# A vision tower's patch projection, linear attention and expert layer on one core: a second weight queue, sigmoid scores, and helper steps put in another order

## The chip, the cores and the metric

The kernel runs on one core of one Trainium2 chip, as one program. The metric is the device time of one execution in microseconds (us). Engines are named as in the profile: PE (TensorE), DVE (VectorE), ACT (ScalarE), POOL (GpSimd) and SP (SyncE, which here only issues transfers).

## What is computed

The reference takes 32 images of 49 patches (1568 tokens, 768 values each), projects them to 256 channels, and adds an attention layer and an expert layer, each with a layer norm ahead. Cut to what matters:

```python
h = patches @ W.T + b                                     # [32, 49, 256]
n = layernorm(h)
xn = layer_norm(n) * gamma + beta                         # the attention's own norm and residual n
Q, K, V, gate = (xn @ W?.T + b? for each), silu on gate   # 16 heads of 64
S_t = alpha * S_(t-1) + k_t v_t ;  o_t = q_t S_t          # linear attention with a decay per key row
h = h + n + (o * gate) @ WO.T + bO
x = layernorm(h)
scores = sigmoid(x @ gate_w.T)                            # 32 experts in 8 groups
sc = scores + gate_bias; best 4 groups by the sum of their best two; best 8 experts of those
combine = 2.5 * scores of the 8 / their sum
h = h + sum_e combine_e * (silu(x @ Wg_e) * (x @ Wu_e)) @ Wd_e + two shared experts
```

## The kernel before, in words

The 1568 tokens are four blocks of 392 (`BLOCKS`, `BT`), each of four groups of 98 rows. Every product is done in three passes (`three_pass`, L545: low weights by high data, high by high, high by low), so each operand is split in a high part (a copy to fp32r, by ACT or POOL) and a low part (a subtraction, by DVE or POOL). PE's eight banks are handed round by semaphores; every engine has its program written out by hand, in the order in which it runs, and that order with the waits sets everything.

*Patch projection.* SP loads block 0's patches and the token weights in three pieces each, in turn (`load_patches`, L407), then block 1, the constants, and blocks 2 and 3 as their buffers come free. ACT makes high parts (`split_patch`, L1448), DVE and POOL low parts (L987, L1802), PE `patch_project` (L554), into banks 0 and 1 for even blocks, 6 and 7 for odd ones. `copy_h` (ACT, L1464) takes the result out, `turn_h` (PE, L593) turns it into token rows in bank pair 2 or, for block 3, 6 (`norm_bank`, L396). For blocks 0 and 1 DVE takes the statistics from the bank (`statistics`, L1070, `normalize`, L1089) and ACT makes the residual (`residual`, L1480); for blocks 2 and 3 `keep_h` (ACT, L1475) stores the rows first, and `late_terms` (DVE, L1106) does both blocks together. `turn_z` (PE, L599) turns the normalized rows back to channels, `affine` (ACT, L1513) makes the high part of xn and `attention_input` (POOL, L1811) its low part.

*Attention.* `project` (PE, L625) makes keys, queries, values and gates of one chunk of 128 channels and one block; DVE scales keys and queries by decay tables, PE's `score` (L648) and `mix_values` (L676) follow. One step takes 7.3 us of full PE; there are 32 (`turn`, L691). Beside them POOL splits the next chunk's weights (`split_rest`, L1784) and prepares sums of expert weights.

*Out-projection, second norm, routing.* Per block `out_project`, `turn_y`, DVE's `norm` (L1291), `turn_h2`, `turn_x3`, `route` (PE, L797) and `route_exp` (ACT, L1640: exp of minus the logits). DVE's `route_groups` (L1242) turns two blocks' exps into scores (add one, reciprocal), chooses groups; `route_experts` (L1274) chooses experts and makes the weights. `route_groups(0)` stands between norms 2 and 3. POOL's `add_sums` and `sums_low` (L1911) prepare sums of x3 for the experts.

*Experts.* Two shared experts over four blocks (`shared_up`, `shared_hidden` on DVE, `shared_down`, `add_shared`), then 16 pairs of experts (`half_pair`, L868 on PE, L1388 on DVE). PE's first half pair needs DVE's `shared_hidden(3)`; its last products need DVE's `second_ups` (L1365), which stands behind `route_experts(1)`. DVE's program there reads:

```python
            add_shared(0)
            shared_hidden(2)
            add_shared(1)
            route_groups(1)
            shared_hidden(3)
            add_shared(2)
            route_experts(1)
            pair_units(1, 1, first=True)
```

## Time and profile before

| | |
|---|---|
| median of 3 runs | 760.1 us (759.38 to 760.39) |
| the profiled execution's own time | 763.02 us |
| its span, first to last instruction | 761.2 us |
| PE busy | 735.0 us of the span (97%) |
| DVE, ACT, POOL busy | 562.0, 368.4, 366.6 us |
| PE in 0 to 71.68 us | busy 60.83 us, mean granted clock 0.95 |
| PE in 330 to 390 us | busy 51.38 us, mean granted clock 0.94 |
| PE in 71.68 to 330 us, and from 390 us on | busy 256.93 of 258.32, and 365.83 of 371.20 us |

### The profile page before, as it was taken

To read this page: it belongs to the slowest core of one execution; us is meant where nothing else is said; L and a number is where in the kernel's file an instruction comes from. 1 tells how busy PE (TensorE), PEld (TensorE's weight loads), DVE (VectorE), ACT (ScalarE), POOL (GpSimd) and SP (SyncE) were. 2 spreads that over 40 slices of the span, in tenths; PEclk is the share of its full clock that TensorE was granted. 3 is DMA by queue.
4 is the path that set the end of the run, shared out by engine and by line. 5 is a ranking of instruction groups with operands and counts; after the bars stand their busy time and mean duration, and the time that the engine had idled before them with its cause. 6 is when DMAs were issued, how large, how long until landed. Compare 5 with 4: busy or idle time off the path is not lost.

```text
span 761.2 us, 17345 instructions
## 1 busy us (share of the span) xinstructions
PE 735.0 (97%) x5776; PEld 715.5 (94%) x5776; DVE 562.0 (74%) x1393; ACT 368.4 (48%) x778; POOL 366.6 (48%) x360
## 2 busy tenths in 40 slices
PE   8888999999999999989899999999999999999997
PEld 7888999999999998979799999999999999999997
DVE  6886787777777773497977877778668777687776
ACT  5566322222212225857355556456565565655643
POOL 4516899946747417865624333333333334333332
PEclk9999999999999999999899999999999999999999
DMA  7500555544233301000244334443344444454322
GB/s 259 184 1 24 201 194 198 192 141 156 92 110 119 133 2 42 1 1 28 78 146 181 125 114 168 160 161 133 107 162 165 162 136 104 157 174 161 125 65 106
DMA packets 43729, 94.49 MB, mean 124 GB/s; under 512 B 4640, under 2 KB 22176, under 8 KB 43680
## 3 DMA queue, kind: packets, MB, share of 16 engines
...
## 4 chain that ended last, share of the span: by engine, by line
PE 87%; DVE 9%; ACT 2%; issue 1%; DMA 1%; SPq 0%; DVEq 0%; ACTq 0%
PE bank L548 15%; PE bank L549 14%; PE bank L550 14%; PE bank L895 10%; PE bank L897 10%; PE bank L896 10%; PE bank L656 4%; PE bank L684 3%; PE bank L661 3%; PE bank L643 2%; DVE moving_parts L987 1%; PE bank L589 1%; DMA gated_heads<-in_w_tok 1%; PE bank L581 1%; DVE work L1313 1%
## 5 line engine op out<-in xcount | busy, mean ns | idle before, releaser
L1958 POOL TENSOR_TENSOR gated_heads<-gated_heads,weights_tok_out 128x392 f32<-128x392 f32 x128 | 129.5, 1031 | 244.6 <-ACT gated_heads L1737 200.8
L1339 DVE TENSOR_TENSOR token_store<-bank,token_store 128x392 f32<-128x392 f32 x136 | 70.0, 556 | 82.3 <-PE bank L550 82.3
L1737 ACT ACTIVATE gated_heads<-bank 128x392 f32<-128x392 f32 x128 | 61.0, 512 | 104.3 <-PE bank L897 103.5
L548 PE MATMUL bank<-moving_parts,weights_tok_out 128*128 128x392 f32 x240 | 84.3, 351 | 2.7 <-DVE moving_parts L987 2.2
L1544 ACT ACTIVATE work<-bank,small 128x392 f32<-128x392 f32 x32 | 18.8, 589 | 121.1 <-DVE gated_heads L1187 118.9
L548 PE MATMUL bank<-xn_hi,weights_even 128*128 128x392 f32 x160 | 58.6, 366 | 4.4 <-DVE work L1296 2.9
L549 PE MATMUL bank<-xn_hi,weights_even 128*128 128x392 f32 x160 | 55.0, 344 | 0.0
L550 PE MATMUL bank<-xn_lo,weights_even 128*128 128x392 f32 x160 | 54.6, 341 | 0.0
L1705 ACT ACTIVATE bank<-bank 128x392 f32<-128x392 f32 x64 | 29.7, 481 | 42.0 <-PE bank L897 41.7
L548 PEld LDWEIGHTS bank<-moving_parts,weights_tok_out 128*128 128x128 f32 x240 | 45.6, 190 | 4.7 <-ACT weights_tok_out L1457 2.6
L550 PE MATMUL bank<-moving_parts,weights_even 128*128 128x392 f32 x144 | 49.2, 342 | 0.0
L549 PE MATMUL bank<-moving_parts,weights_even 128*128 128x392 f32 x144 | 49.0, 340 | 0.0
L1159 DVE SCALAR_TENSOR_TENSOR work<-bank,channel_params,powers_q 64x392 f32<-64x392 f32 x64 | 40.0, 625 | 9.8 <-PE bank L550 9.4
L548 PE MATMUL bank<-xn_hi,weights_odd 128*128 128x392 f32 x128 | 46.7, 365 | 0.0
L548 PE MATMUL bank<-moving_parts 128*128 128x392 f32 x128 | 43.8, 342 | 1.4 <-issue 1.4
L550 PE MATMUL bank<-moving_parts,weights_odd 128*128 128x392 f32 x128 | 43.7, 342 | 0.0
L549 PE MATMUL bank<-xn_hi,weights_odd 128*128 128x392 f32 x128 | 43.7, 341 | 0.0
L1168 DVE SCALAR_TENSOR_TENSOR work<-bank,channel_params,powers_q 64x64 f32<-64x64 f32 (+1 forms) x192 | 43.6, 283 | 0.0
L549 PE MATMUL bank<-moving_parts,weights_odd 128*128 128x392 f32 x128 | 43.5, 340 | 0.0
L550 PE MATMUL bank<-xn_lo,weights_odd 128*128 128x392 f32 x128 | 43.5, 340 | 0.0
L1147 DVE SCALAR_TENSOR_TENSOR work<-bank,channel_params,powers_k 128x64 f32<-128x64 f32 (+1 forms) x64 | 25.6, 462 | 22.2 <-PE bank L550 22.2
L1677 ACT ACTIVATE moving_parts<-gated_heads 128x392 fp32r<-128x392 f32 x72 | 34.2, 524 | 13.5 <-DVE gated_heads L1331 9.4
...
## 6 DMA issues: line engine op xcount, KB each, us to landing
weights_tok_out<-comb_dram SPq DMA_DIRECT2D x128, 196.0 KB, 3.4
...
```

Of the source, the lines that this page charges most:

```text
L548: pe.matmul(dst, wl, xh, start=first, stop=False)
L549: pe.matmul(dst, wh, xh, start=False, stop=False)
L550: mm = pe.matmul(dst, wh, xl, start=False, stop=last)
L895: pe.matmul(dst[:, 0:BT], wl, x[0], start=start, stop=True, skip_group_check=True)
L896: pe.matmul(dst[:, 0:BT], wh, x[0], start=False, stop=True, skip_group_check=True)
L897: return pe.matmul(dst[:, 0:BT], wh, x[1], start=False, stop=True, skip_group_check=True)
L1159: dve.scalar_tensor_tensor(out=q_dec[rows, h, 0:BT].rearrange("p (g t) -> p g t", g=GROUPS), in0=src, scalar=q_bias, in1=tab_q[rows, bass. ...
L1168: ins = dve.scalar_tensor_tensor(out=near_queries(rows, h, j), in0=src[:, :, q0:q0 + NEAR_Q[j]], scalar=q_bias, in1=table.rearrange("p (o ...
L1339: ins = dve.tensor_tensor(acc(b, m), bank[first_bank + m][:, 0:BT], acc(b, m), ALU.add)
L1677: act.activation(hid_at(t, e, 0), source[e][:, 0:BT], ACT.Copy).then_inc(s_hid_hi, 1)
L1737: act.activation(silu_g[t][e], bank[e if t == 0 else 2 + e][:, 0:BT], ACT.Silu).then_inc(s_silu_done, 1)
L1958: pool.tensor_tensor(weighted[t][e], silu_g[t][e], comb[t][:, e * BT:(e + 1) * BT], ALU.mult).then_inc(s_weighted_done, 1)
```

## The change

The three loads of the token weights go from SP's queue to ACT's, ahead of all else on ACT. `turn_h(2)` writes into the bank pair that the patch projection of block 2 has just left, and stands before the last twelve products of block 3 rather than behind them; the wait for `keep_h(2)` now stands before the first projection, and that for the residual between the two halves of the first projection. The high and low parts of xn are made and signalled by half (128 channels) rather than by block. The statistics of blocks 2 and 3 are taken each as soon as its rows are kept. PE waits for `affine(2)` inside score 1 rather than before it, and does four idle products on the identity before that score. POOL splits the third odd patch of block 2 before the first chunk's low weights, and every low-weight subtraction in two halves. ACT makes the scores with one sigmoid; DVE's addition and reciprocal go, and each pair of blocks has a score buffer of its own. `route_groups` becomes `group_scores` and `best_groups`; for the second pair of blocks the first of them stands before `add_shared(1)`. POOL's `sums_low(0)` goes behind `experts_input(2)`, and its low splits of the first pair's weights are moved: those of gates and ups to the first shared block, that of the downs to the last. Line numbers in the changed kernel differ.

```diff
-        r_exp, r_score, r_choice, r_a, r_b, r_c, comb_tok = (rview(i * GE, GE) for i in range(7))
+        r_even, r_odd, r_choice, r_a, r_b, r_c, comb_tok = (rview(i * GE, GE) for i in range(7))
+        r_scores = [r_even, r_odd]
...
-            return 6 if b == BLOCKS - 1 else 2
+            return (2, 2, 0, 6)[b]
...
                     sp.dma_start(patch_raw[b % 2][:, cols], patches[:, b, cols]).then_inc(s_patch_in[b % 2][i], 16)
-                    if b == 0:
-                        cols = slice(k0 * D, k1 * D)
-                        sp.dma_start(tok_raw[:, cols], w_tok[:, cols]).then_inc(s_tokw_in[i], 16)
...
-                if 1 <= b <= KEPT:
+                if b == 1:
                     pe.wait_ge(s_res_done, b)
                 turn_tokens(h_ch, s_h_turned, first_bank=norm_bank(b))
...
-            def idle_products(count):
+            def idle_products(count, to, src=ident):
                 for _ in range(count):
-                    pe.matmul(bank[5][:, 0:2 * P], gate[:, 0:P], gate[:, 0:2 * P], start=True, stop=True)
+                    pe.matmul(bank[to][:, 0:src.shape[1]], src[:, 0:P], src[:, :], start=True, stop=True)
 
             pe.wait_ge(s_og_done, 1)
-            idle_products(4)
+            idle_products(4, 5, gate[:, 0:2 * P])
...
                     turn_z(b - 1)
+                    if b == KEPT:
+                        turn_h(b)
                     patch_project(b + 1, range(early, KP))
-                    turn_h(b)
+                    if b < KEPT:
+                        turn_h(b)
                 else:
...
-                pe.wait_ge(s_xn_split, b + 1)
+                early = isinstance(c, int) and c == 0
+                if not early:
+                    pe.wait_ge(s_xn_split, 2 * (b + 1))
                 hi, lo = weight_parts(wbuf[w], CHUNK_COLS)
                 ready = (s_k_proj, s_q_proj, s_v_proj, s_g_proj)
                 for m in mats:
                     if not first:
                         pe.wait_ge((s_k_scaled, s_q_scaled, s_v_copied, s_gated)[m], it)
-                    cols = [slice((m * KD + k) * P, (m * KD + k + 1) * P) for k in range(KD)]
-                    three_pass(bank[m][:, 0:BT], [
-                        (hi[:, cols[k]], lo[:, cols[k]], xn_at(0, k, b), xn_at(1, k, b), k == 0, k == KD - 1)
-                        for k in range(KD)]).then_inc(ready[m], 1)
+                    for k in range(KD):
+                        cols = slice((m * KD + k) * P, (m * KD + k + 1) * P)
+                        if early:
+                            pe.wait_ge(s_xn_split, 2 * b + k + 1)
+                        mm = three_pass(bank[m][:, 0:BT], [
+                            (hi[:, cols], lo[:, cols], xn_at(0, k, b), xn_at(1, k, b), k == 0, k == KD - 1)])
+                    mm.then_inc(ready[m], 1)
...
+                if isinstance(it, int) and it == 1:
+                    pe.wait_ge(s_xn_read, 2 * (BLOCKS - 1))
                 if mixed:
                     mix_values(it - 1)
...
+            pe.wait_ge(s_h_kept, 2)
             project(0, 0, 0, 0, first=True, mats=(0, 1))
             turn_h(BLOCKS - 1)
-            pe.wait_ge(s_h_kept, 2)
+            pe.wait_ge(s_res_done, KEPT)
...
             turn_z(BLOCKS - 2)
-            pe.wait_ge(s_xn_read, 2 * (BLOCKS - 1))
+            pe.wait_ge(s_k_scaled, 2)
+            idle_products(4, 0)
             score(1, 1)
...
+            def late_statistics(i):
+                dve.wait_ge(s_h_kept, 2 * (i + 1))
+                for g in range(GROUPS):
+                    ins = dve.bn_stats(late_stat[i][:, g, :], res(KEPT + i)[:, g * D:(g + 1) * D])
+                ins.then_inc(s_stats, 1)
...
+            late_statistics(0)
             scale_keys(0, 0, 0)
             scale_queries(0, 0)
+            late_statistics(1)
             late_terms()
...
-            def route_groups(i):
-
-                score3 = r_score.rearrange("p (g e) -> p g e", e=EXPERTS)
+            def group_scores(i):
+
+                score3 = r_scores[i].rearrange("p (g e) -> p g e", e=EXPERTS)
                 choice3 = r_choice.rearrange("p (g e) -> p g e", e=EXPERTS)
-                dve.wait_ge(s_exp_done, 2 * (i + 1))
+                dve.wait_ge(s_scored, 2 * (i + 1))
                 if i >= 1:
                     dve.wait_ge(s_comb_done, i)
-                r_op(dve.tensor_scalar(r_a, r_exp, 1.0, None, ALU.add))
-                r_op(dve.reciprocal(r_score, r_a))
...
+            def best_groups(i):
+
                 for g in range(2 * GROUPS):
...
-                    route_groups(0)
+                    group_scores(0)
+                    best_groups(0)
...
+            group_scores(1)
             add_shared(1)
-            route_groups(1)
+            best_groups(1)
             shared_hidden(3)
...
+            for i, (k0, k1) in enumerate(PARTS):
+                act.dma_start(tok_raw[:, k0 * D:k1 * D], w_tok[:, k0 * D:k1 * D]).then_inc(s_tokw_in[i], 16)
...
-                act.activation(xparts[0][:, :, b * BT:(b + 1) * BT], xn_ch.rearrange("p (k t) -> p k t", k=KD),
-                               ACT.Copy).then_inc(s_xn_done, 1)
+                for k in range(KD):
+                    act.wait_ge(s_xn_read, 2 * b + k + 1)
+                    act.activation(xn_at(0, k, b), xn_ch[:, k * BT:(k + 1) * BT], ACT.Copy).then_inc(s_xn_done, 1)
...
             residual(1)
+            keep_h(2)
             copy_h(3)
-            keep_h(2)
...
-            def route_exp(b):
+            def score_experts(b):
                 act.wait_ge(s_logits, b + 1)
-                if b >= 2:
-                    act.wait_ge(s_r_step, 1)
-                act.activation(r_exp.rearrange("p (g b e) -> p g b e", g=GROUPS, b=2)[:, :, b % 2, :],
+                act.activation(r_scores[b // 2].rearrange("p (g b e) -> p g b e", g=GROUPS, b=2)[:, :, b % 2, :],
                                bank[6][0:GT, 0:GROUPS * EXPERTS].rearrange("p (g e) -> p g e", g=GROUPS),
-                               ACT.Exp, scale=-1.0).then_inc(s_exp_done, 1)
+                               ACT.Sigmoid).then_inc(s_scored, 1)
...
-                pool.tensor_tensor(lo, src, hi.bitcast(F32), ALU.subtract).then_inc(done, 1)
+                n = src.shape[1] // 2
+                for cols in (slice(0, n), slice(n, 2 * n)):
+                    ins = pool.tensor_tensor(lo[:, cols], src[:, cols], hi[:, cols].bitcast(F32), ALU.subtract)
+                ins.then_inc(done, 1)
...
+            def attention_input(b):
                 for k in range(KD):
-                    ins = pool.tensor_tensor(xn_at(1, k, b), src[:, k * BT:(k + 1) * BT],
-                                             xn_at(0, k, b).bitcast(F32), ALU.subtract)
-                ins.then_inc(done, 1)
-
-            def attention_input(b):
-                pool.wait_ge(s_xn_done, b + 1)
-                low_part(b, xn_ch, s_xn_split)
+                    pool.wait_ge(s_xn_done, 2 * b + k + 1)
+                    pool.tensor_tensor(xn_at(1, k, b), xn_ch[:, k * BT:(k + 1) * BT],
+                                       xn_at(0, k, b).bitcast(F32), ALU.subtract).then_inc(s_xn_split, 1)
...
-            split_patches(2, (1, 3))
+            split_patches(2)
             split_rest(*split_chunk(0, CHUNK_COLS), s_chunk_split, 0)
-            split_patches(2, (5,))
             split_patches(3)
...
                     add_sums(0)
-                    sums_low(0)
                 experts_input(b)
+            sums_low(0)
...
                     experts_input(BLOCKS - 1)
+                    split_low(G0, 1, 0, 1, s_wsplit_lo)
+                    split_low(G1, 2, 2, 2, s_wsplit_lo)
                 if b == 1:
                     add_sums(1)
-                    split_low(G0, 1, 0, 1, s_wsplit_lo)
-                if b == 2:
-                    split_low(G1, 2, 2, 2, s_wsplit_lo)
+                if b == 3:
                     split_low(DOWN, 2, 4, 3, s_dsplit_lo)
```

PE, from the transposes of block 1's normalized rows on (L589 turns z, L581 turns h, L548 to L550 are the three passes; those on `moving_parts` are patch products, those on `xn_hi` the first projection). Before:

```order
L589 MATMUL bank<-identity,gated_heads 128x98 [waits xn_read,z_done]
L589 MATMUL bank<-identity,gated_heads 128x98 x7
L548 MATMUL bank<-moving_parts,weights_tok_out 128x392 [waits patch_lo,patch_hi]
L549 MATMUL bank<-moving_parts,weights_tok_out 128x392
...
L581 MATMUL bank<-identity,gated_heads 98x128 [waits res_done,h_copied]
L581 MATMUL bank<-identity,gated_heads 98x128 x7
L548 MATMUL bank<-xn_hi,weights_even 128x392 [waits xn_split,chunk_split]
L549 MATMUL bank<-xn_hi,weights_even 128x392
```

Now (the same functions stand at L585, L577 and L544 to L546):

```order
L585 MATMUL bank<-identity,gated_heads 128x98 [waits xn_read,z_done]
L585 MATMUL bank<-identity,gated_heads 128x98 x7
L577 MATMUL bank<-identity,gated_heads 98x128 [waits h_copied]
L577 MATMUL bank<-identity,gated_heads 98x128 x7
L544 MATMUL bank<-moving_parts,weights_tok_out 128x392 [waits patch_lo,patch_hi]
L545 MATMUL bank<-moving_parts,weights_tok_out 128x392
...
L544 MATMUL bank<-xn_hi,weights_even 128x392 [waits xn_split,chunk_split,h_kept]
L545 MATMUL bank<-xn_hi,weights_even 128x392
```

The transposes of block 2 have gone ahead of the twelve patch products and wait for one thing less; the first projection waits for the kept rows.

DVE, from shared block 2 on: L1331 makes hidden values, L1339 adds down products, L1249 to L1267 are route_groups(1). Before:

```order
L1331 TENSOR_TENSOR gated_heads<-bank,gated_heads 128x392 x2
L1339 TENSOR_TENSOR token_store<-bank,token_store 128x392 x2
L1249 TENSOR_SCALAR router<-router 98x256
L1250 RECIPROCAL router<-router 98x256
L1251 TENSOR_TENSOR router<-router,route_b 98x256
...
L1262 TENSOR_TENSOR router<-router 98x64
L1264 MAX router<-router 98x8 x8
L1267 MEMSET router 98x8x4
```

Now (L1344, L1352, and from L1260 the routing):

```order
L1344 TENSOR_TENSOR gated_heads<-bank,gated_heads 128x392 x2
L1260 TENSOR_TENSOR router<-router,route_b 98x256
L1264 TENSOR_TENSOR router<-router 98x128
...
L1271 TENSOR_TENSOR router<-router 98x64
L1352 TENSOR_TENSOR token_store<-bank,token_store 128x392 x2
L1276 MAX router<-router 98x8 x8
L1279 MEMSET router 98x8x4
```

Two operations are gone, and the addition of the down products stands after the group scores rather than before them.

POOL, around norm 3: L1909 ends add_sums(0), L1914 is sums_low(0), L1896 experts_input, L1937 the low parts of hidden values. Before:

```order
L1909 TENSOR_TENSOR work<-gated_heads,powers_q 128x392
L1914 TENSOR_TENSOR row_sums_first<-powers_q,row_sums_first 128x392 x3
L1914 TENSOR_TENSOR row_sums_first<-work,row_sums_first 128x392
L1896 TENSOR_TENSOR xn_lo<-gated_heads,xn_hi 128x2x392
L1937 TENSOR_TENSOR moving_parts<-gated_heads,moving_parts 128x392 x2
L1896 TENSOR_TENSOR xn_lo<-gated_heads,xn_hi 128x2x392
```

Now (L1922, L1927, L1910 and L1950):

```order
L1922 TENSOR_TENSOR work<-gated_heads,powers_q 128x392
L1910 TENSOR_TENSOR xn_lo<-gated_heads,xn_hi 128x392 x2
L1927 TENSOR_TENSOR row_sums_first<-powers_q,row_sums_first 128x392 x3
L1927 TENSOR_TENSOR row_sums_first<-work,row_sums_first 128x392
L1950 TENSOR_TENSOR moving_parts<-gated_heads,moving_parts 128x392 x2
L1910 TENSOR_TENSOR xn_lo<-gated_heads,xn_hi 128x392 x2
```

The four operations on row sums have gone behind experts_input(2), and that is two operations rather than one.

## Rows read from the trace of the kernel before

**Rows 1.** Page, part 1: engine, busy us, share of the span, instructions

```profile
PE 735.0 (97%) x5776; PEld 715.5 (94%) x5776; DVE 562.0 (74%) x1393; ACT 368.4 (48%) x778; POOL 366.6 (48%) x360
```

**Rows 2.** Waits of PE: line, waited for: us in total, times, longest us

```profile
PE bank L548 <- DVE work L1296: 2.9, 1, 2.9
PE bank L589 <- DVE gated_heads L1096: 2.9, 2, 2.2
```

**Rows 3.** Windows (us): PE, PEld, DVE, ACT, POOL busy (instructions); PEclk, DMA, GB/s

```profile
28.00:34.00 6.00, 4.52 (x21) 4.47 (x22) 4.50 (x15) 4.53 (x10) 1.03 (x1) 0.72 0.29 87
60.00:66.00 6.00, 6.00 (x68) 5.67 (x64) 2.22 (x6) 2.72 (x6) 5.12 (x4) 0.72 0.01 3
340.00:342.00 2.00, 0.08 (x1) 0.08 (x1) 1.90 (x5) 0.00 (x0) 0.00 (x0) 1.00 0.00 0
370.00:378.00 8.00, 5.97 (x17) 5.46 (x18) 7.76 (x36) 2.61 (x6) 5.40 (x6) 0.57 0.00 0
```

**Rows 4.** Timelines of SP's queue, ACT, DVE: start us, us; and a window

```profile
3.07 0.44 SPq L415 DMA_DIRECT2D gated_heads<-in_w_tok  x1
...
9.49 0.42 ACT L1457 ACTIVATE weights_tok_out<-gated_heads 128x256 fp32r<-128x256 f32 x1 [1.09 <-DMA gated_heads<-in_w_tok]
...
10.37 6.79 DVE L987 TENSOR_TENSOR moving_parts<-gated_heads,moving_parts 128x392 fp32r<-128x392 f32 x6 [0.87 <-ACT moving_parts L1452]
...
2.00:4.00 2.00, 2.00 (x6) 1.64 (x5) 0.55 (x1) 0.62 (x4) 0.00 (x0) 1.00 0.84 208
```

**Rows 5.** Timelines of POOL, DVE and PE, 24 to 31 us

```profile
24.59 2.40 POOL L1786 TENSOR_TENSOR weights_even<-weights_raw,weights_even 128x1024 fp32r<-128x1024 f32 x1
...
24.63 2.38 DVE L1086 TENSOR_SCALAR small<-small 98x4 f32<-98x4 f32 x1
...
29.48 1.29 PE L589 MATMUL bank<-identity,gated_heads 98*128 98x98 f32 x8 [2.23 <-DVE gated_heads L1096]
```

**Rows 6.** Timelines of POOL, PE and DVE, 48 to 60 us

```profile
48.15 2.01 POOL L1807 TENSOR_TENSOR xn_lo<-gated_heads,xn_hi 128x392 fp32r<-128x392 f32 x2 [8.79 <-ACT xn_hi L1523]
...
50.26 0.42 PE L548 MATMUL bank<-xn_hi,weights_even 128*128 128x392 f32 x1 [1.21 <-issue]
...
58.87 0.78 PE L656 MATMUL bank<-work,router 128*80 128x68 f32 x8 [2.10 <-ACT gated_heads L1520]
...
57.91 0.70 DVE L1168 SCALAR_TENSOR_TENSOR work<-bank,channel_params,powers_q 64x64 f32<-64x64 f32 x3
```

**Rows 7.** Timelines of DVE and PE, 327 to 347 us

```profile
327.63 3.42 DVE L1313 TENSOR_SCALAR work<-work,small 98x256 f32<-98x256 f32 x4
330.98 1.12 DVE L1249 TENSOR_SCALAR router<-router 98x256 f32<-98x256 f32 x1
332.13 1.75 DVE L1250 RECIPROCAL router<-router 98x256 f32<-98x256 f32 x1
...
340.58 1.29 DVE L1296 TENSOR_TENSOR work<-bank,token_store 98x512 f32<-98x512 f32 x2
...
344.41 1.38 DVE L1313 TENSOR_SCALAR work<-work,small 98x256 f32<-98x256 f32 x4
...
345.85 0.90 PE L589 MATMUL bank<-identity,work 98*128 98x98 f32 x8 [0.84 <-DVE work L1313]
```

**Rows 8.** Timelines of DVE and PE, 361 to 384 us

```profile
361.48 1.04 DVE L1339 TENSOR_TENSOR token_store<-bank,token_store 128x392 f32<-128x392 f32 x2 [1.57 <-PE bank L550]
...
363.26 1.75 DVE L1250 RECIPROCAL router<-router 98x256 f32<-98x256 f32 x1
...
371.34 1.04 DVE L1331 TENSOR_TENSOR gated_heads<-bank,gated_heads 128x392 f32<-128x392 f32 x2
...
373.24 0.83 DVE L1277 MAX8 router<-router 98x8 f32<-98x32 f32 x8
...
383.01 1.02 DVE L1370 TENSOR_TENSOR gated_heads<-bank,powers_k 128x392 f32<-128x392 f32 x2
...
371.96 0.70 PE L895 MATMUL bank<-xn_hi,moving_parts 128*128 128x392 f32 x1 [2.48 <-DVE gated_heads L1331]
```

32 lines of the change are left out of this document (12 added, 20 removed).

## The prediction

> **What bounds the kernel now.** I read the page first, then the waits of PE, then windows of two to eight microseconds, and last the timelines where PE stands still. The page says PE is busy 735.0 of 761.2 us [rows 1]: a change can only win back PE's 26 us of idle time and what PE does at its low clock. The list of waits puts almost all of that idle time into two places, the first 72 us (patch projection, first layer norm, first attention steps) and 330 to 390 us (second norm, routing, shared experts, first expert pair) [rows 2]. Between and behind them PE is full, and there an earlier helper wins nothing. The windows show the second loss: in three stretches the granted clock is at its 1.2 GHz level for part of the time. A mean of 0.72 over 6 us is 6 x 0.28 = 1.7 us of full-speed work lost, twice, and 0.57 over 8 us is 3.4 us [rows 3]. Each of these stretches comes behind a wait of over 2 us [rows 5, 6, 8]; but the wait of 2.9 us around 341 us has no drop behind it, the window shows 1.00 [rows 2, 3]. So a wait of two or three us can cost the clock and need not.
>
> In the first place the chain runs over DVE. Its six splits start at 10.37, when ACT has split what came last of the first load (ACT starts at 9.49, released by the transfer issued at 3.07) [rows 4]. Later a 98x4 operation of DVE takes 2.38 us and ends at 27.01; POOL's 1024-column subtraction runs from 24.59 to 26.99, so DVE stood behind POOL. PE gets the normalized rows at 29.48, after 2.23 us of idling [rows 5]. In the second place norm 3 waits behind route_groups(0): its first addition starts at 340.58, and PE waits 2.9 us for it and 0.84 us for the normalized rows [rows 2, 7]. Then shared_hidden(3) stands behind route_groups(1) until 371.34, and PE waits 2.48 us for that [rows 8].
>
> **The change, part by part.** Times are moved by hand along the program's order. The sum is made against the profiled execution, 763.0 us with a span of 761.2; the median of the runs is 760.1, 2.9 us lower, and I take the same difference off it.
>
> *Second weight queue.* ACT issues the three token-weight loads beside SP. The last piece is issued some 1.4 us earlier than 3.07 (three issues of 0.44 us go before it no longer) [rows 4]. From 2 to 4 us the core moved only 208 GB/s [rows 4], so there is room for an earlier start. ACT's table load moves back by those three issues and still ends near the first landing. At least 0, if bandwidth decides; at most 1.9, the issue plus a better filled start. I take 1.0, since the issues move by 1.4 and some of that goes to block 1's patches, which move up too. The Trainium skill (DMA: Bandwidth & Descriptors, Rules for kernel authors) says that spreading DMAs over SP and ACT brings no bandwidth and only saves issue time; taken strictly this term is 0, and the sum 1.0 us smaller.
>
> *POOL's splits.* The third odd patch goes ahead of the weight subtraction, and this runs in two halves. DVE's 98x4 operation can now stand behind one patch (POOL's 392-column operations take 1.0 us each, 2.01 for two [rows 6]) or a half of 1.2 us, not 2.40 [rows 5]. Of the 2.38 us some 1.3 come back (at least 1.0; at most 2.2, when it meets a gap). PE's wait of 2.23 us shrinks to 0.9 [rows 5]. Halving all later weight splits adds about 0.1 us each to POOL, under a full PE: nothing.
>
> *The clock behind it.* With 0.9 us of wait I expect the drop after 29 us to stay away: 1.7 us back [rows 3]. The wait before the next block's normalized rows, 0.7 us (2.9 less 2.2 [rows 2]), becomes about 1.1, since PE is now earlier than DVE's statistics: -0.4.
>
> *Third block in the patch banks, halves signalled.* turn_h(2) goes ahead of twelve products, so keep_h(2) is done before they end, copy_h(3) and affine(1) follow at once, and POOL starts on the first half of xn 0.5 us earlier. project(0,1) waited 1.21 us for POOL's end at 50.16 [rows 6]; by my order it comes at 46.35 and the rows are there at 46.0. 1.2 us back (bounds 0.5 and 1.2). The new wait for keep_h(2) lies before the first projection, which reaches it 0.7 us late: nothing.
>
> *Idle products, later wait.* PE waited 2.10 us before score 1, for affine(2) to free the banks. That wait now stands inside the score. What is late next is DVE: its last scaled queries end at 57.91 + 0.70 = 58.6, only 0.3 us before PE's start at 58.87 [rows 6]. So wait and DVE chain move together, with about 2 us still idle in two pieces and four small products between: the wait itself gives 0. If the clock holds there, 1.7 us come back [rows 3].
>
> The start thus gives 1.0 + 1.3 + 1.7 - 0.4 + 1.2 + 1.7 = 6.5 us, if the clock holds twice.
>
> *Sigmoid, row sums moved.* Each route_groups loses an addition and a reciprocal, 1.12 + 1.75 us in the first [rows 7]. POOL's first row-sum splits move from beside norm 2 to beside norm 3. Norm 2's four scalings, 3.42 us against 1.38 undisturbed [rows 7], come clear for the most part, and so does one routing operation that stood 1.5 us behind POOL. I place norm 3's first addition at 335.2 instead of 340.58. PE's wait of 2.9 us goes entirely. Norm 3's scalings now meet POOL, so x3 is ready at 342.3 and PE has its transposes at 342.35 instead of 345.85 [rows 7]: 3.5 us (bounds 1.5 and 3.75, the two waits). ACT still loads a table for each score, so sigmoid saves nothing there.
>
> *Group choice moved.* route_groups(1) is split around add_shared(1). DVE idled 1.57 us before that addition [rows 8]; group_scores(1) now fills this. DVE's shared_hidden(3) comes earlier by 3.5 (from above) + 1.57 + 2.6 (again addition and reciprocal, 1.75 of it [rows 8]) + 0.2 = 7.9 us, at 363.4. PE's wait of 2.48 us and the low clock behind it [rows 3, 8] are gone, and PE becomes faster than DVE: DVE's row from the start of route_experts(1) at 373.24 to second_ups at 383.01 [rows 8] moves as a whole and sets when PE can go on. By my count of 42 products PE waits for it some 1.6 us. The middle gives DVE's 7.9 us, not PE's sum of waits and clock.
>
> *Sum.* 6.5 + 7.9 = 14.4 us. Two waits of about 2 and 1.6 us are left, before score 1 and in pair 1, and of the four waits over 2 us in the trace three cost the clock. The likeliest is that one of the two does, for 1.7 us. 763.0 - 12.7 = 750.3 profiled, **747.4 us** as a median. Own range 745.5 to 749.5.
>
> **The rivals.** *Both waits cost the clock:* 749.1 us, up to 751 if the queue gives nothing. Three drops out of four waits speak for it, the shorter waits and the idle products against. The Trainium skill (TensorE: Matmul & The Clock Gate, Part 4: PE-mode transpose) says that transposes do not count as busy for the clock as matmuls do; before score 1 PE does transposes between the two pieces of its wait, and by that rule the drop there is likely. The 341 us window, idle and at full clock, is the row against it [rows 3].
>
> *Neither does:* 745.7, and down to 743 if the queue gives its 1.9.
>
> *POOL takes back what it gives:* the moved row sums and weight splits stand in front of norm 3 and route_experts. If every scaling of norm 3 waits as norm 2's did, x3 is 2.0 us later (3.42 less 1.38 [rows 7]), and route_experts(0) and (1) may lose one POOL operation of 1 us each. The middle gives 4 us instead of 7.9: 751.3, with bounds 750 and 754.
>
> *Slower than before:* the low clock persists. In pair 1, from PE's new wait for second_ups on, each us at the low level costs 0.5 us. To lose the 14.4 us the low level has to last 29 us; from there the change is slower, and over 32 us by more than 0.2%. The longest low stretch so far has 8 x 0.43 / 0.5 = 6.9 us [rows 3], which speaks against it. 40 us would give 766.
>
> *It does nothing:* the wins of the first 72 us vanish if POOL cannot bring the next chunk's weights earlier, and DVE's in pair 1 if the operand sums' transfer is late. POOL's own start moves with PE's, so I hold little of it: within 0.2% of before.
>
> **How the numbers follow.** A measurement of this kernel tells about 0.2%, 1.5 us. Forecast 0.48; both clocks lost 0.20; none lost 0.12; POOL takes back 0.15; nothing 0.02; slower 0.03. Faster is 0.95, same 0.02, slower 0.03. The range takes in forecast, both clock cases and most of the POOL case: 742.5 to 753.
>
> **What would show it.** ACT's split of the last first-block weights near 8.5 instead of 9.49; the 98x4 operation under 1.3 us; project(0,1) without a wait; turn(0) starting 5 to 6.5 us earlier. No wait of PE for norm 3's addition; x3's transposes 3 to 4 us earlier relative to the stage's start; group_scores(1) without idling ahead of it; no wait for shared_hidden(3); a new wait of 1 to 2 us for second_ups, 7 to 8 us earlier in that stage. The prediction is wrong if the waits only change their names: PE idle over 20 us, or windows with the low clock lasting longer than 10 us in all.

## The result, and the profile after

The changed kernel takes **751.4 us** (median of four runs, 750.89 to 751.54), the one before beside it 760.25 us (759.38 to 761.88). The ratio is 0.988, with a 95% interval of 0.986 to 0.990: about 9 us faster. I had forecast 747.4 us, with a range from 742.5 to 753.

The profiled execution took 750.89 us with a span of 748.6. Part 1 of its page:

```profile
PE 732.0 (98%) x5784; PEld 715.2 (96%) x5784; DVE 555.3 (74%) x1389; ACT 368.9 (49%) x782; POOL 369.0 (49%) x375
```

PE is idle for 748.6 - 732.0 = 16.6 us, where it was 26.2 [rows 1]. PE's list of waits (engine and line <- what it waited for: us in total, times, longest us):

```profile
PE bank L903 <- DVE gated_heads L1383: 3.1, 1, 3.1
PE bank L585 <- DVE gated_heads L1104: 1.6, 2, 1.1
PE bank L903 <- issue: 1.5, 1, 1.5
PE bank L603 <- DVE work L999: 1.4, 1, 1.4
```

The 2.9 us for norm 3's addition are gone, and of the 2.9 us for the normalized rows of the first two blocks [rows 2] 1.6 are left. One wait of 3.1 us is new: for second_ups, line 1383. The windows that answer to [rows 3]:

```profile
28.00:34.00 6.00, 6.00 (x38) 5.80 (x37) 4.25 (x14) 5.59 (x15) 2.38 (x3) 1.00 0.22 83
60.00:66.00 6.00, 5.75 (x55) 5.33 (x55) 4.40 (x14) 4.97 (x10) 4.71 (x7) 1.00 0.00 0
370.00:378.00 8.00, 6.81 (x31) 6.74 (x32) 7.48 (x16) 4.79 (x11) 2.01 (x2) 0.79 0.08 20
```

The first 72 us hold no low clock; pair 1 has one stretch, 8 x 0.21 = 1.7 us of full-speed work. The timelines at the start answer to [rows 4 to 6] (DVE's second 1.88 is the two splits of block 1 ahead of the norm):

```profile
9.01 6.81 DVE L995 TENSOR_TENSOR moving_parts<-gated_heads,moving_parts 128x392 fp32r<-128x392 f32 x6 [0.80 <-ACT moving_parts L1469]
...
19.56 1.88 DVE L995 TENSOR_TENSOR moving_parts<-gated_heads,moving_parts 128x392 fp32r<-128x392 f32 x2
...
23.30 1.03 DVE L1094 TENSOR_SCALAR small<-small 98x4 f32<-98x4 f32 x1
...
26.80 0.89 PE L585 MATMUL bank<-identity,gated_heads 98*128 98x98 f32 x8 [0.46 <-DVE gated_heads L1104]
...
65.02 1.60 DVE L1156 SCALAR_TENSOR_TENSOR router<-bank,channel_params,powers_k 128x64 f32<-128x64 f32 x4 [1.39 <-PE bank L546]
```

And in the middle, to [rows 7, 8]:

```profile
328.69 1.29 DVE L1308 TENSOR_TENSOR work<-bank,token_store 98x512 f32<-98x512 f32 x2
...
348.11 1.24 DVE L1344 TENSOR_TENSOR gated_heads<-bank,gated_heads 128x392 f32<-128x392 f32 x2 [2.42 <-ACT gated_heads L1688]
349.26 1.06 DVE L1260 TENSOR_TENSOR router<-router,route_b 98x256 f32<-98x256 f32 x1
...
351.30 1.12 DVE L1265 TENSOR_TENSOR router<-router 98x128 f32<-98x128 f32 x1
352.46 0.95 DVE L1267 TENSOR_TENSOR router<-router 98x64 f32<-98x64 f32 x1
...
358.27 1.04 DVE L1344 TENSOR_TENSOR gated_heads<-bank,gated_heads 128x392 f32<-128x392 f32 x2
...
365.46 4.26 DVE L1300 TENSOR_SCALAR router<-router 98x32 f32<-98x32 f32 x8
...
370.58 1.02 DVE L1383 TENSOR_TENSOR gated_heads<-bank,powers_k 128x392 f32<-128x392 f32 x2
...
335.37 0.89 PE L585 MATMUL bank<-identity,work 98*128 98x98 f32 x8 [0.22 <-DVE work L1325]
...
371.19 0.45 PE L903 MATMUL bank<-xn_hi,moving_parts 128*128 128x392 f32 x1 [3.12 <-DVE gated_heads L1383]
```

Five places that every kernel here passes cut the profiled execution into pieces. The start of each, as the timelines have it, and the differences:

| piece | before | after | gain | forecast |
|---|---|---|---|---|
| start to PE's first transposes of normalized rows | 29.48 | 26.80 | 2.68 | 2.3 |
| to DVE's first router row of the third step | 42.24 | 38.22 | 4.02 | 4.2 |
| to PE's transposes of x3, block 3 | 274.13 | 270.35 | 3.78 | 3.5 |
| to second_ups of pair 1 | 37.16 | 35.21 | 1.95 | 4.4 |
| to the end of the span | 378.2 | 378.0 | 0.2 | -1.7 (the stretch left over) |
| span | 761.2 | 748.6 | 12.6 | 12.7 |

The first two rows take in four terms of the sum. Two places between them keep these apart: PE's transposes of block 1's normalized rows, and its first products of score 1. Before (score 1 starts at 58.87 [rows 6]) and after:

```profile
39.95 0.89 PE L589 MATMUL bank<-identity,gated_heads 98*128 98x98 f32 x8 [0.68 <-DVE gated_heads L1096]
```

```profile
36.25 0.90 PE L585 MATMUL bank<-identity,gated_heads 98*128 98x98 f32 x8 [1.11 <-DVE gated_heads L1104]
...
54.17 0.76 PE L660 MATMUL bank<-work,router 128*80 128x68 f32 x8 [1.06 <-issue]
```

So the second piece is 10.5 + 18.9 + 12.9 us before and 9.5 + 17.9 + 10.9 us after.

The total is the forecast's, the last two rows are not. The experiments ask where they come from, what the parts are worth, and why a profile that gained 12.6 us goes with medians that differ by 9.

### The profile page after: what moved, and what is told of

It is laid out like the page before. It is cut to its first block, busy times and chain, and to the rows that moved or that the text cites. A ratio compares the mean times of both kernels' runs of the same rounds, so it can differ in the third digit from the quotient of the medians.

```text
span 748.6 us, 17377 instructions
## 1 busy us (share of the span) xinstructions
PE 732.0 (98%) x5784; PEld 715.2 (96%) x5784; DVE 555.3 (74%) x1389; ACT 368.9 (49%) x782; POOL 369.0 (49%) x375
## 4 chain that ended last, share of the span: by engine, by line
PE 89%; DVE 8%; ACT 1%; issue 1%; DMA 1%; ACTq 0%; DVEq 0%
PE bank L544 15%; PE bank L546 14%; PE bank L545 14%; PE bank L903 11%; PE bank L905 10%; PE bank L904 10%; PE bank L660 4%; PE bank L690 3%; PE bank L665 3%; PE bank L647 2%; DVE moving_parts L995 1%; DMA gated_heads<-in_w_tok 1%; PE bank L585 1%; PE bank L577 1%; DVE work L1325 1%
## 5 line engine op out<-in xcount | busy, mean ns | idle before, releaser
L1352 DVE TENSOR_TENSOR token_store<-bank,token_store 128x392 f32<-128x392 f32 x136 | 70.1, 556 | 81.5 <-PE bank L546 81.5
L544 PE MATMUL bank<-moving_parts,weights_tok_out 128*128 128x392 f32 x240 | 84.2, 351 | 0.6 <-DVE moving_parts L995 0.6
L1561 ACT ACTIVATE work<-bank,small 128x392 f32<-128x392 f32 x32 | 18.9, 590 | 118.9 <-DVE gated_heads L1196 118.4
L544 PE MATMUL bank<-xn_hi,weights_even 128*128 128x392 f32 x160 | 57.7, 361 | 0.0
L546 PE MATMUL bank<-xn_lo,weights_even 128*128 128x392 f32 x160 | 54.3, 339 | 0.0
L546 PE MATMUL bank<-moving_parts,weights_even 128*128 128x392 f32 x144 | 49.2, 341 | 0.0
L544 PEld LDWEIGHTS bank<-moving_parts,weights_tok_out 128*128 128x128 f32 x240 | 45.9, 191 | 1.5 <-issue 1.4
L544 PE MATMUL bank<-xn_hi,weights_odd 128*128 128x392 f32 x128 | 46.7, 365 | 0.0
L544 PE MATMUL bank<-moving_parts 128*128 128x392 f32 x128 | 43.8, 342 | 0.5 <-issue 0.5
L546 PE MATMUL bank<-moving_parts,weights_odd 128*128 128x392 f32 x128 | 43.7, 342 | 0.0
L546 PE MATMUL bank<-xn_lo,weights_odd 128*128 128x392 f32 x128 | 43.5, 339 | 0.0
L1370 DVE TENSOR_TENSOR gated_heads<-gated_heads 128x392 f32<-128x392 f32 x64 | 38.5, 640 | 2.0 <-POOL gated_heads L1971 2.0
L1156 DVE SCALAR_TENSOR_TENSOR work<-bank,channel_params,powers_k 128x64 f32<-128x64 f32 (+1 forms) x64 | 25.6, 463 | 19.0 <-PE bank L546 18.9
```

What stands on the lines that cost most here:

```text
L544: pe.matmul(dst, wl, xh, start=first, stop=False)
L546: mm = pe.matmul(dst, wh, xl, start=False, stop=last)
L1352: ins = dve.tensor_tensor(acc(b, m), bank[first_bank + m][:, 0:BT], acc(b, m), ALU.add)
L1370: dve.tensor_tensor(hidden[1][e], up_second[e], weighted[1][e], ALU.mult).then_inc(s_hidden_done, 1)
```

## The experiments

Each kernel was timed in five rounds beside the kernel before, four kernels to a set, each set on another chip. Medians of before were 761.54, 760.75 and 761.52 us in the three sets (of 11, 9 and 11 runs). The pieces below are the table's, from each kernel's own profile; "lost" is full-speed work lost to the low clock behind second_ups, from its windows (before: 0, since the stretch of [rows 3] around 374 us lies ahead of it, as does low clock worth 3.4 us at 362 to 374 us in start_only and 1.7 us at 358 to 366 us in downs_back).

| kernel | median us | ratio to before (95%) | first | second | third | fourth | last | lost |
|---|---|---|---|---|---|---|---|---|
| start_only | 756.3 | 0.994 (0.992-0.995) | 26.3 | 38.0 | 274.1 | 37.2 | 378.4 | 0 |
| mid_only | 755.3 | 0.992 (0.990-0.994) | 29.2 | 40.8 | 270.4 | 35.2 | 379.0 | 3.4 |
| one_queue | 752.4 | 0.988 (0.986-0.990) | 27.0 | 39.2 | 270.3 | 35.2 | 379.2 | 3.4 |
| score_back | 752.8 | 0.989 (0.987-0.991) | 26.0 | 38.2 | 270.4 | 35.2 | 378.7 | 3.4 |
| after_again | 751.1 | 0.988 (0.986-0.990) | 26.0 | 38.1 | 270.3 | 35.2 | 378.4 | 0 |
| one_scaling | 746.4 | 0.981 (0.979-0.983) | 26.8 | 38.2 | 270.4 | **30.5** | 378.3 | 0 |
| fill_pair | 751.4 | 0.989 (0.987-0.991) | 26.2 | 39.2 | 270.4 | 35.2 | 377.5 | 0 |
| downs_back | 752.0 | 0.988 (0.987-0.990) | 26.8 | 38.2 | 270.3 | 35.9 | 378.4 | 0 |
| extra_products | 752.4 | 0.989 (0.987-0.991) | 26.0 | 39.2 | 270.4 | 35.2 | 379.5 | 1.7 |
| pool_exp | 755.6 | 0.993 (0.991-0.995) | 28.1 | 38.3 | **273.1** | **36.4** | 378.2 | 0 |
| bank_choice | 753.4 | 0.990 (0.988-0.992) | 26.2 | **40.3** | 270.4 | **34.7** | 379.0 | 3.4 |
| sums_back | 754.5 | 0.991 (0.989-0.993) | 26.8 | 38.2 | **272.1** | **35.8** | 378.3 | 1.7 |

Where a part is not undone, the third and fourth pieces repeat to 0.1 us from kernel to kernel. So they tell more than the medians, which differ by 0.8 us between sets of the same kernel, and by more than 1 us with the first of before (760.25). The first two pieces repeat less well: together they are 64.1 to 65.4 us in the nine profiles with the changed kernel's start. Two things vary there: DVE's splits ahead of the first norm take 1.03 or 1.88 us, and in fill_pair and extra_products PE waits 0.8 us more for DVE ahead of the second block's rows, behind a 98x4 operation that met POOL (1.14 us). A median 1 us above the changed kernel's, in a set where before too is 1 us higher, shows nothing by itself.

**start_only and mid_only.** The kernel before, with the edits of the first 72 us alone, and with those of the middle alone:

```diff
 # changed in mid_only, as before in start_only:
+    r_scores = [r_even, r_odd]; ACT.Sigmoid; group_scores / best_groups
+    sums_low(0) behind the loop; split_low(G0, ...), split_low(G1, ...) at b == 0, DOWN at b == 3
 # changed in start_only, as before in mid_only (both lists cut):
+    act.dma_start(tok_raw ...); norm_bank (2, 2, 0, 6); s_xn_split by halves
+    split_patches(2); split_rest in halves; late_statistics; idle_products(4, 0)
```

> The kernel before with the changes of the first 72 us alone: second weight queue, POOL's splits, third block in the patch banks, halves signalled, late statistics split, idle products with the later wait. My theory: the two places are independent, and the start is worth what the trace shows at the third router row (6.7 us), so 753.6 us. Rival: two low-clock stretches (3.4 us) of the profiled execution before are not there in its usual executions, and the start is worth 3 to 5 us, 755.5 to 757. In either case the trace shows DVE's six splits at 9.0, the 98x4 operation near 1.0 us, no wait ahead of project(0,1), and the middle as before: PE's wait of 2.9 us for norm 3's addition and of 2.5 us for shared_hidden(3).

> The kernel before with the changes of the middle alone: sigmoid, group choice split, row sums and weight splits of POOL moved. My theory: independent of the start, worth 5.7 us of DVE's chain up to second_ups, so 754.5 us. Rival: the middle's gain is bounded by DVE and comes to the same 12 us together with the start only because PE arrives earlier; alone it gives under 3 us, 757 or more. If the clock is what differs between the profiled execution before and its others, the low stretch in pair 1 decides: 753 without one, 754.7 with one.

Measured 756.3 and 755.3 us: ratios of 0.994 and 0.992, 4.7 and 6.2 us of 760, together 10.9 against 9.1 for both, equal within the intervals (1.2 us each). In the traces the pieces are those of the whole: start_only has the third and fourth piece of before (PE waits 2.9 and 2.6 us there again), mid_only has 270.4 and 35.2. The rival that the middle is worth under 3 us alone is out. For the start my theory (753.6 us) failed and its rival holds: 756.3 lies within its 755.5 to 757, and the gain of 4.7 us within its 3 to 5. The profile's 6.7 us take in what that one execution of before lost. mid_only is the kernel before up to 300 us; its windows there:

```profile
30.00:36.00 6.00, 6.00 (x30) 5.83 (x29) 3.44 (x11) 5.83 (x12) 1.92 (x2) 0.72 0.00 1
60.00:66.00 6.00, 5.75 (x70) 5.23 (x66) 3.74 (x9) 4.14 (x8) 4.89 (x4) 1.00 0.01 3
```

It has the first low stretch of [rows 3] and not the second, and its second piece is 40.8, not 42.2 us. The finer places in it:

```profile
39.68 0.89 PE L588 MATMUL bank<-identity,gated_heads 98*128 98x98 f32 x8 [0.66 <-DVE gated_heads L1095]
...
58.59 0.78 PE L655 MATMUL bank<-work,router 128*80 128x68 f32 x8 [2.10 <-ACT gated_heads L1522]
```

Up to score 1 they are before's, 10.5 and 18.9 us; the rest is 11.4, not 12.9. So the stretch at 60 us cost 1.5 us in the profiled execution, but another execution of the same program does without it, behind the same wait of 2.10 us.

**after_again.** The changed kernel itself (no edit).

> The changed kernel once more, beside more runs of the one before. If the size that I missed comes from the clock of the executions of before (mean 0.988 to 0.995 in eleven runs, 759.4 to 762.5 us) and not from the changed kernel, the ratio is 0.987 to 0.988 again, the changed kernel's runs show clocks of 0.995 to 0.998, and they lie within 1 to 2 us of each other. If the changed kernel has as many low stretches in other executions as before, its median is 753 or more.

The ratio is 0.988 again. The spans and mean clocks of its five executions were 748.0 (1.000), 748.8 (0.998), 749.8 (0.995), 748.8 (0.998), 749.9 (0.998). Those of before, 31 executions, were 756.7 to 761.1 us at 0.988 to 0.995. The profiled execution of before, 763.02 us, lies above all 35 runs of before, of which the highest took 762.88.

**one_queue.** The token weights' issues back on SP:

```diff
                     sp.dma_start(patch_raw[b % 2][:, cols], ...)
+                    if b == 0: sp.dma_start(tok_raw[:, cols], w_tok[:, cols]) ...
-            for i, (k0, k1) in enumerate(PARTS): act.dma_start(tok_raw[:, k0 * D:k1 * D], ...)
```

> The changed kernel with the token weights issued on SP between the patches again. My theory: DVE's six splits start 1.4 us later (10.4 instead of 9.0) and all that hangs on them too: 1.4 us slower, 752.8. Rival, by the Trainium skill's rule (DMA: Bandwidth & Descriptors, Rules for kernel authors) that a second queue brings no bandwidth: the landing is the same, 0 to 0.3 us, 751.4 to 751.7. A third: the wait that follows for POOL absorbs part, 0.7 us.

752.4 us, 0.9 to 1.3 over the changed kernel's two medians, but the ratio to before is 0.988 as there: the times do not resolve it. In the trace its six splits start here:

```profile
10.05 6.81 DVE L998 TENSOR_TENSOR moving_parts<-gated_heads,moving_parts 128x392 fp32r<-128x392 f32 x6 [0.73 <-ACT moving_parts L1469]
```

That is 1.04 us behind 9.01; before had 10.37, and the other profiles with the second queue start them between 8.97 and 9.27. The second queue is worth 1.0 to 1.4 us at the start, nearer to my 1.0 than to the 0 that I took from the Trainium skill's rule (DMA: Bandwidth & Descriptors, Rules for kernel authors). That rule leaves the issue time as a saving, and issue time is what was saved here.

**score_back.** The wait back ahead of score 1, without idle products:

```diff
-            pe.wait_ge(s_k_scaled, 2)
-            idle_products(4, 0)
+            pe.wait_ge(s_xn_read, 2 * (BLOCKS - 1))      # and no longer inside score 1
             score(1, 1)
```

> The changed kernel with the wait for the freed banks ahead of score 1 again and without the four idle products there. My theory: the wait as such is worth nothing, the clock is: if idle time before score 1 (about 1.9 us in one piece instead of two of 0.5 and 1.1) brings the low level back, one stretch of 1.7 us, 753.1 us. Rival: the clock holds all the same, since the chip fell there behind 2.1 us and the other waits near it are gone: 751.4 us and a granted clock of 1.00 between 54 and 72 us.

PE waits as before, and the clock holds:

```profile
53.28 0.79 PE L660 MATMUL bank<-work,router 128*80 128x68 f32 x8 [2.13 <-ACT gated_heads L1534]
```

```profile
60.00:66.00 6.00, 5.76 (x69) 5.49 (x70) 4.26 (x13) 4.12 (x9) 5.13 (x7) 1.00 0.01 3
```

The second piece is 38.2, as in the changed kernel, and from block 1's rows on it is 0.2 us longer. Neither the wait's place nor the idle products are worth more, as the chain argument said, and the low level did not follow this wait here. The median of 752.8 (750.63 to 754.41) has more spread than a difference.

**pool_exp.** Two parts undone that lie 300 us apart:

```diff
-            split_patches(2)
+            split_patches(2, (1, 3))
             split_rest(...)                      # whole, not in halves
+            split_patches(2, (5,))
-                               ACT.Sigmoid)
+                               ACT.Exp, scale=-1.0)
+                r_op(dve.tensor_scalar(r_a, r_scores[i], 1.0, None, ALU.add))
+                r_op(dve.reciprocal(r_scores[i], r_a))
```

> The changed kernel with two parts undone that lie far apart, so that the trace tells each alone: POOL's first weight subtraction whole and ahead of the third odd patch again (start), and exponential, addition and reciprocal in the place of sigmoid (middle). My theory: at the start PE's transposes of block 0 come 1 to 2 us later and the low stretch at 30 us is back; in the middle group_scores(0) and (1) are longer by 1.1 + 1.75 and 0.8 + 1.75 us, all of it in DVE's chain: x3's transposes of block 3 come 2.5 us later relative to the start's shift, second_ups another 2.5. Sum 7 us, 758. Rival for the middle: POOL and DVE stand apart otherwise then, and only one of the two costs: 755.

755.6 us, the rival's number. The first piece is 28.1, of which 9.01 go to the start of the six splits; the remainder is 19.1 as before (29.48 - 10.37), where the changed kernel has 17.8 in one execution and 16.9 in the other. So POOL's order and halves together are worth 1.3 to 2.2 us in this piece. PE's wait is back, and no low clock behind it:

```profile
28.13 0.90 PE L585 MATMUL bank<-identity,gated_heads 98*128 98x98 f32 x8 [2.17 <-DVE gated_heads L1104]
```

```profile
28.00:34.00 6.00, 5.87 (x40) 5.82 (x41) 4.51 (x17) 5.69 (x13) 1.05 (x2) 1.00 0.11 45
```

The second block's rows follow at 37.58, 9.5 us behind the first as in the changed kernel, where before has 10.5: the low stretch there cost 1.0 us net of the wait that it shortened.

In the middle the third piece grows by 2.7 us, the fourth by 1.2 only. The exponential's two operations take 0.98 + 1.75 us there too, but what follows is shorter, since less of it meets POOL: the first 98x64 operation takes 0.23 us, against 0.95 after.

**bank_choice.** Two others undone:

```diff
-            return (2, 2, 0, 6)[b]               # and turn_h(2), keep_h(2) at their old places
+            return 6 if b == BLOCKS - 1 else 2
-            group_scores(1)
             add_shared(1)
+            group_scores(1)
             best_groups(1)
```

> The changed kernel with two other parts undone, again far apart: the third block's banks and order (start), and the group scores of the second half behind add_shared(1) again (middle). My theory: PE waits 1.2 us again ahead of project(0,1), and DVE idles some 1.5 us before add_shared(1) with second_ups as much later: 753.8. Rival: DVE already waits 2.4 us for ACT ahead of shared_hidden(2), so that shared_down(1) is done when it comes to add_shared(1), and the split around it is worth nothing: 752.3.

The second piece is 2.1 us longer. PE's waits in it that the changed kernel has not, or shorter (the last, 0.5 there):

```profile
47.59 0.76 PE L657 MATMUL bank<-work 128*80 128x68 f32 x8 [0.71 <-DVE work L1173]
...
52.82 0.86 PE L585 MATMUL bank<-identity,gated_heads 98*128 98x98 f32 x8 [0.97 <-issue]
```

Against after_again PE is 0.9 us later up to the transposes ahead of score 0, in short pauses, 0.9 more at score 0, and 0.5 more ahead of the next transposes. The wait of 1.21 us for POOL that before has [rows 6] is not among them: with the halves kept, this is neither before's program nor the changed one, and its 2.1 us are not what the third block gained over before. The fourth is 0.5 us *shorter*. DVE's timeline shows both sides of the split choice:

```profile
352.49 1.04 DVE L1348 TENSOR_TENSOR token_store<-bank,token_store 128x392 f32<-128x392 f32 x2 [1.59 <-PE bank L546]
353.45 0.41 DVE L1256 TENSOR_TENSOR router<-router,route_b 98x256 f32<-98x256 f32 x1
...
354.84 0.28 DVE L1261 TENSOR_TENSOR router<-router 98x128 f32<-98x128 f32 x1
355.15 0.23 DVE L1263 TENSOR_TENSOR router<-router 98x64 f32<-98x64 f32 x1
```

DVE idles 1.59 us for add_shared(1), just as in [rows 8]. But the group scores behind it run from 353.45 to 356.17, 2.7 us; ahead of it (changed kernel) they run from 349.26 to 354.20, 4.9 us. In the changed kernel they stand beside these operations of POOL:

```profile
349.01 1.04 POOL L1920 TENSOR_TENSOR powers_q<-gated_heads 128x392 f32<-128x392 f32 x1
350.00 1.22 POOL L1922 TENSOR_TENSOR work<-gated_heads,powers_q 128x392 f32<-128x392 f32 x1
351.19 2.13 POOL L1950 TENSOR_TENSOR moving_parts<-gated_heads,moving_parts 128x392 fp32r<-128x392 f32 x2
```

The idling was filled with waiting for POOL.

**sums_back** and **downs_back.** POOL's row sums, and its weight splits, at the places of before:

```diff
 # sums_back
                     add_sums(0)
+                    sums_low(0)
                 experts_input(b)
-            sums_low(0)
 # downs_back
-                    split_low(G0, ...); split_low(G1, ...)      # at b == 0
+                # G0 at b == 1, G1 and DOWN at b == 2
```

> The changed kernel with POOL's four splits of the first row sums beside norm 2 again. My theory: they slow norm 2's scalings by 2 us (2.3 to 3.4 and an operation of the routing beside), norm 3 and x3's last transposes come 2 us later, PE is full behind them and everything moves with it: 753.1. Rival: they slow norm 3's less in return (1 us of it), and the sum is under 0.5 us: 751.5.

> The changed kernel with POOL's three splits of the first pair's weights at the places of before (one block later, the last one a block earlier). My theory: group_scores(1) no longer meets POOL in two of its operations (1.12 and 0.95 us where before showed 0.28 and 0.23), so DVE's chain up to second_ups is up to 1.5 us shorter, but the first products of the pair wait for their low parts; net 0 to 1 us faster. Rival: the splits are then late for the first products, PE waits over 1 us ahead of pair 1 and it is 1 us slower. If POOL's work only meets other operations of DVE instead, no change.

sums_back takes 754.5 us. The third piece grows by 1.7 us and the fourth by 0.6: moving the sums is worth 2.3, more than my theory's 2. downs_back takes 752.0, the fourth piece grows by 0.6: with the splits at the old places group_scores(1) meets POOL longer, not less (two 98x64 operations of 1.32 us each), though the last scalings are 0.8 us shorter:

```profile
352.78 1.32 DVE L1268 TENSOR_TENSOR router<-router 98x64 f32<-98x64 f32 x1
354.02 1.32 DVE L1269 TENSOR_TENSOR router<-router 98x64 f32<-98x64 f32 x1
```

My expectation of a gain failed.

**fill_pair.** PE kept busy in its 3.1 us (each product on the identity shows as two instructions in the trace):

```diff
                 for e in range(2):
                     pe.wait_ge(s_fifth_kept, done + e + 1)
+                    if first and e == 1:
+                        for _ in range(14):
+                            pe.matmul(bank[5][:, BT:BT + 120], ident[:, :], ident[:, 0:120], start=True, stop=True,
+                                      skip_group_check=True)
                     product(bank[4 + e], e, U1, x_sum[3]).then_inc(s_cross, 1)
```

> The changed kernel with 14 products of 128x120 on the identity, nobody's result, ahead of the last six products that PE has before its wait of 3.1 us for second_ups (columns 392 to 511 of a bank, which nothing uses). They take about 2.8 us, so the wait shrinks to about 0.3 and no work comes later. My theory: the low level behind this wait follows PE's idling, and with PE busy it stays at full clock: 1.7 us faster per stretch, 749.7 us or less. Rival: the level falls there whatever PE does in the wait: 751.4.

751.4 us: no change.

```profile
367.81 3.28 PE L937 MATMUL bank<-identity 128*128 128x120 f32 x28
```

```profile
370.00:378.00 8.00, 7.67 (x47) 6.97 (x47) 7.67 (x18) 5.30 (x13) 2.02 (x2) 1.00 0.07 15
```

PE is busy and the clock is full, which would fit my theory, but the changed kernel in after_again idled 3.12 us at the same place and had full clock as well:

```profile
370.24 0.45 PE L903 MATMUL bank<-xn_hi,moving_parts 128*128 128x392 f32 x1 [3.12 <-DVE gated_heads L1383]
...
373.33 0.45 PE L903 MATMUL bank<-row_sums_second,moving_parts 128*128 128x392 f32 x1 [0.32 <-DVE moving_parts L1375]
...
385.14 0.41 PE L903 MATMUL bank<-xn_hi,weights_tok_out 128*128 128x392 f32 x1 [0.82 <-issue]
...
390.42 0.41 PE L544 MATMUL bank<-moving_parts 128*128 128x392 f32 x1 [0.76 <-issue]
```

```profile
370.00:378.00 8.00, 7.44 (x42) 7.04 (x43) 6.53 (x14) 6.69 (x16) 2.02 (x2) 1.00 0.18 37
```

So the low level there comes in some executions and not in others, and one stretch costs nothing that the last piece shows. The reason is in the last rows: without a stretch PE waits 0.32, 0.82 and 0.76 us up to 392 us, and in the profiled execution with one only this remains:

```profile
391.05 0.41 PE L544 MATMUL bank<-moving_parts 128*128 128x392 f32 x1 [0.53 <-issue]
```

Across the table above the last piece is 377.5 to 378.4 us where 0 or 1.7 us are lost, and 378.7 to 379.2 where 3.4 are (extra_products apart).

**extra_products.** Eight products more behind it:

```diff
+                    if isinstance(p, int) and p == 1 and half == 1 and e == 0:
+                        idle_products(8, 0)
                     product(bank[e], e, G0, x00, start=True).then_inc(s_first, 1)
```

> The changed kernel with eight products of 128x128 on the identity, nobody's result, between the two halves of pair 1 (behind the turned routing weights), some 1.7 us of PE's time: as much as one low stretch took. My theory: PE has slack there, since it waits for the operand sums' transfer behind (in the execution without a low stretch it waits 0.32 + 0.82 + 0.76 us up to 392 us, in the one with it 0.53), so 0 to 0.3 us slower, 751.4. Rival, my prediction's price for such a stretch: 1.7 us slower, 752.8.

```profile
373.64 2.80 PE L603 MATMUL bank<-identity 128*128 128x128 f32 x16
```

They took 2.8 us, part of it at the low level, not the 1.7 that I meant. The last piece is 379.5, 1.4 us over the changed kernel's with the same stretch; the median of 752.4 is 1.0 to 1.3 over, by the ratios 0.8. Part of the added work is absorbed, on top of the stretch, and the rest is paid: neither expectation fits by itself. PE has slack there, about as much as one stretch needs, and little more.

**one_scaling.** Less work on DVE in front of second_ups:

```diff
-                r_op(dve.tensor_scalar(r_sum, r_sum, 1e-20, None, ALU.add))
+                r_op(dve.tensor_scalar(r_sum, r_sum, 1.0 / ROUTE_SCALE, 1e-20, ALU.mult, ALU.add))
                 r_op(dve.reciprocal(r_inv, r_sum))
-                for g in range(2 * GROUPS):
-                    ins = dve.tensor_scalar(comb_tok[...], r_a[...], r_inv[:, g:g + 1], ROUTE_SCALE, ...)
+                dve.tensor_tensor(comb_tok3, r_a3, r_inv.rearrange("p (g o) -> p g o", o=1)
+                                  .broadcast_to([GT, 2 * GROUPS, EXPERTS]), ALU.mult)
```

> The changed kernel with the eight scalings of 98x32 at the end of route_experts (2.55 us in the first, 4.26 in the second) joined to one multiplication of 98x256 with the reciprocals repeated, the factor 2.5 put into the sum's addition. My theory: DVE is what bounds the middle now, so second_ups comes 3 us earlier, PE's wait of 3.1 us for it falls under 0.5, and one low stretch of 1.7 us goes: 747 us. First rival: the wait goes but the low stretch stays (it comes with the transposes and the low load there): 748.5. Second rival: something else is late at the same place (weights over DRAM to POOL, ACT), and PE waits there: 750.5 or more.

**746.4 us**, faster than both kernels (ratio to before 0.981, 0.979 to 0.983):

```profile
364.09 0.97 DVE L1299 TENSOR_TENSOR router<-router 98x256 f32<-98x256 f32 x1
...
365.93 1.02 DVE L1382 TENSOR_TENSOR gated_heads<-bank,powers_k 128x392 f32<-128x392 f32 x2
```

```profile
PE bank L585 <- DVE gated_heads L1104: 1.6, 2, 1.1
```

The operation takes 0.97 us in place of 4.26, and the fourth piece falls by 4.7 us: 3.3 of them here, the others from group scores that meet POOL less (3.4 us in place of 4.9). The earlier scalings, 1.9 us shorter as well, gave nothing by themselves: DVE waited for PE behind them. The row above is the longest entry in PE's list of waits; the one for second_ups is gone. That DVE bounded this piece is shown.

## Why the prediction was right, and where it was not

**What bounds the kernel** held: the gain came from the two places named, and everything between and behind them stayed (third piece less the norm's gain; last piece within 1 us, but for extra_products).

**Second queue**, 1.0: 1.36 in the profile, 1.04 in one_queue. **POOL's splits**, 1.3 with bounds 1.0 and 2.2: 1.3 to 2.2, by the order of the operations. The 98x4 operation (1.03 us) stood behind one patch split; in no profile did it meet a half of the weight subtraction, so the halving is not shown to give anything here. **Third block**, 1.2: 1.0, from 18.9 to 17.9 us between block 1's rows and score 1, where mid_only has 18.9 as well. The term was right.

**The clock behind it**, 1.7 - 0.4 = 1.3: 1.0, from 10.5 to 9.5 us between the two blocks' rows. Here both the later wait (1.11 us in place of 0.68) and the stretch came as said; pool_exp has the long wait of 2.17 us and the 9.5 us all the same, so that the shorter wait keeps the clock up is not shown. **The clock before score 1**, 1.7: 2.0 (12.9 to 10.9 us). Of these 1.5 are the stretch of one execution, and nothing shows that the change removed it: it is missing in mid_only, which has the old wait, and in score_back, which has it back. The other 0.5 us mid_only has too (11.4); which edit gives them is open. The rival by which the transposes between the two pieces of this wait bring the low clock is out for these profiles: none of the twelve with the changed start shows it between 50 and 66 us. The odds built on "each of these stretches comes behind a wait of over 2 us" (three drops out of four waits) did not hold: the waits of 2.1 to 3.1 us in pool_exp, score_back and after_again, and the one of 2.1 us in mid_only, have no low clock behind them.

**Sigmoid and row sums**, 3.5 up to the transposes of x3: 3.8. Norm 3's first addition, placed at 335.2 on before's time axis, is at 328.69 + 6.7 = 335.4. Sigmoid alone is 2.7, the sums alone 1.7, together less than their sum.

**Group choice moved**, the rest of the 7.9, 4.4 us: 1.95. This is the step that failed most. "DVE idled 1.57 us before that addition; group_scores(1) now fills this": it does, and lasts 2.2 us longer beside POOL, so the move by itself costs 0.5 us (bank_choice). Addition and reciprocal gave 1.2, not 2.6 (pool_exp). The last scalings took 4.26 us, where before had this:

```profile
379.20 2.94 DVE L1288 TENSOR_SCALAR router<-router 98x32 f32<-98x32 f32 x8
```

The prediction let the row from route_experts(1) to second_ups move "as a whole", 9.8 us long; it is 10.4 now. DVE's chain therefore gains 1.95 us in this piece and PE waits 3.1 us instead of 1.6. I had put such losses in a rival, "POOL takes back what it gives", which put the middle at 4 us against my 7.9; it is 5.7, between the two.

**Less one stretch**, -1.7: it came (370 to 378 us), and cost nothing, since PE has that much slack in pair 1. An overestimated gain (by 2.5 us) and a cost that was none (1.9 us) nearly cancelled, and 12.7 met 12.6 by that luck.

**The median.** "I take the same difference off it", 2.9 us, failed, and it is most of the miss. 751.4 - 747.4 = 4.0 us: 2.9 for that difference, 0.6 between the profiled executions (750.9 against 750.3), of which 0.5 lie outside the span (own time less span is 2.3 us after and 1.8 before), and 0.5 because the changed kernel's profiled execution is at its lower edge. The profiled execution before was a long one, and the three runs behind the 760.1 us were on the low side: against the medians of the later sets it is 1.5 to 2.3 us long, not 2.9. Its first two pieces are 1.7 us longer than mid_only's, 1.5 of them the stretch at 60 us. That this is the whole difference is argued, not shown, since the other executions of before have no trace here. Some of them have a mean clock as low as its 0.990 or lower (they range from 0.988 to 0.995).

The median of the rival "POOL takes back", 751.3, met the measured one by this miss and not by its own working, which has the middle at 4 us. Two bounds among the rivals are mis-added: 749.1 and a queue that gives nothing make 750.1, not 751; 745.7 and a queue that gives 1.9 make 744.8, not 743. Neither enters the forecast.

The slower rival and "it does nothing" are out: PE idles 16.6 us, under the 20 named, and low clock was under 10 us. Of "what would show it", ACT's last split (8.14 us), the 98x4 operation (1.03), the missing waits and the new one came as said; the new wait is 3.1 us, not 1 to 2, and second_ups comes 5.7 us earlier in that stage, not 7 to 8.
